# Routed tiles of a gated cross-attention and mixture-of-experts block: the next tile's transpose moves between the halves of the w1 and w3 products, and the output stores are shared by two queues

**Profile.** The page is one execution under the profiler, slowest core; times in us unless marked ns, Lnnn a source line. Parts: engine busy times, 40 slices in busy tenths (PEclk is TensorE's granted clock), DMA queues, the critical chain, the costliest instruction groups (busy, mean ns, idle before and its releaser), DMA issues.

```text
span 909.4 us, 16740 instructions
## 1 busy us (share of the span) xinstructions
PE 787.8 (87%) x4484; PEld 684.9 (75%) x4485; DVE 453.4 (50%) x916; ACT 285.7 (31%) x572; POOL 505.7 (56%) x361
## 2 busy tenths in 40 slices
PE   4455869888995979999999999998899999999991
PEld 3233667666774869998998998997789998888891
DVE  5886868897867553334333333333233333333331
ACT  1426537456351112222222222222132232222220
POOL 1744075083278670250786751776870587978782
PEclk9776969998998979999999999999899999999997
DMA  7448176189133433352566454464552469779999
GB/s 256 152 134 287 47 286 240 56 318 388 38 153 111 183 111 101 93 166 70 153 188 179 147 150 127 142 196 130 162 188 81 126 191 197 164 164 210 215 188 266
DMA packets 68858, 153.54 MB, mean 169 GB/s; under 512 B 6720, under 2 KB 8768, under 8 KB 68832
## 3 DMA queue, kind: packets, MB, share of 16 engines
q0 software_dynamic: 24400, 70.86, 30.0%
q1 hardware_dynamic: 33920, 61.13, 20.7%
q10 hardware_dynamic: 10512, 21.23, 6.4%
HBM read 85.43 MB, written 67.76 MB: 168 GB/s over the span
## 4 chain that ended last, share of the span: by engine, by line
PE 59%; DVE 12%; POOL 12%; DMA 4%; ACT 4%; issue 4%; ACTq 2%; POOLq 0%; SPq 0%; DVEq 0%
PE bank L600 32%; PE bank L617 14%; POOL ring_lo L436 4%; DMA wa<-in_ctx_dram 3%; PE bank L1013 3%; PE bank L608 3%; POOL acc L570 3%; PE bank L625 2%; PE bank L710 2%; POOL dispatched L474 2%; DVE amax L1454 2%; POOL ring_hi L434 2%; PE bank L728 1%; ACTq L1163 1%; DVE xa L1447 1%
## 5 line engine op out<-in xcount | busy, mean ns | idle before, releaser
L600 PE MATMUL bank<-ring_hi,xr_hi 128*128 x632 | 170.4, 351 | 16.3 <-DVE xr_lo L1917 16.3
L600 PE MATMUL bank<-ring_lo,xr_hi 128*128 x632 | 156.2, 329 | 0.0
L600 PE MATMUL bank<-ring_hi,xr_lo 128*128 x632 | 155.8, 328 | 0.0
L434 POOL CAST ring_hi<-raw 128x1408 fp32r<-128x1408 f32 x34 | 47.0, 1382 | 169.6 <-PE bank L600 158.6
L600 PEld LDWEIGHTS bank<-ring_hi,xr_hi 128*128 128x128 f32 x632 | 107.1, 193 | 40.3 <-issue 40.2
L1069 ACT ACTIVATE ht_hi<-bank 128x384 fp32r<-128x384 f32 x95 | 46.7, 492 | 281.1 <-PE bank L608 281.1
L1926 DVE TENSOR_TENSOR ht_lo<-bank,ht_hi 128x384 fp32r<-128x384 f32 x79 | 44.1, 558 | 170.7 <-ACT ht_hi L1069 170.6
L617 PE MATMUL bank<-ring_hi,ht_hi 112*128 (+3 forms) x285 | 120.4, 422 | 3.6 <-DVE ht_lo L1926 1.3
L600 PEld LDWEIGHTS bank<-ring_lo,xr_hi 128*128 128x128 f32 x632 | 113.6, 192 | 0.0
L600 PEld LDWEIGHTS bank<-ring_hi,xr_lo 128*128 128x128 f32 x632 | 113.5, 192 | 0.0
L570 POOL DMA_INDIRECT acc<-expert_out,out_row x64 | 99.6, 1556 | 24.7 <-issue 24.7
(11 more groups left out here) (181 smaller groups left out, 1295.9 us busy)
## 6 DMA issues: line engine op xcount, KB each, us to landing
raw<-in_L_ffn_w_routed_dram POOLq DMA_DIRECT2D x32, 704.0 KB, 4.9
x_in<-dispatched SPq DMA_DIRECT2D x79, 264.0 KB, 2.9
expert_out<-zero_rows ACTq DMA_DIRECT2D x9, 2304.0 KB, 19.2
expert_out<-y_out SPq DMA_DIRECT2D x79, 256.0 KB, 2.9
raw<-in_L_ffn_w_routed_dram POOLq DMA_DIRECT2D x16, 448.0 KB
dispatched<-zero_rows SPq DMA_DIRECT2D x1, 4224.0 KB, 27.6
acc<-in_x_dram SPq DMA_DIRECT2D x4, 1024.0 KB, 11.4
wa<-in_fside_BxS2xS_dram SPq DMA_DIRECT2D x4, 1024.0 KB, 6.7
```

The costliest lines, as they stand in the source:

```text
L434: g.tensor_copy(hi, raw13[:, :, m, :]).then_inc(s[rounded], 1)
L600: last = mm(outs[m], half[:, c * P:(c + 1) * P], ring13(w, slot_at, c, m), start=(c == 0 and half is x_hi and w is ring13_hi), stop=(c == ...
```

**Old kernel.**

| | before |
|---|---|
| median of 3 runs | 913.25 us (912.56 to 913.78) |
| the profiled execution: its own time | 911.14 us |
| its span, first to last instruction | 909.4 us |
| mean granted TensorE clock | 0.944 of full speed |
| TensorE busy (matmuls) | 787.8 us, 87% of the span |
| GpSimd busy | 505.7 us, 56% |
| VectorE, ScalarE busy | 453.4 us (50%), 285.7 us (31%) |

**Task.**

```
x = x + tanh(g_xattn) * xattn(layernorm(x), gate_up, down)    # int8-like SmoothQuant expert per batch row
n = layernorm(x)                                              # 2048 tokens of 512
scores = sigmoid(n @ gate_w.T) + gate_b                       # 16 experts
weights, indices = top_k(scores, 4); weights /= weights.sum(-1)
shared = silu(n @ w1_shared) * (n @ w3_shared) @ w2_shared
h = silu((n @ w1_routed[e]) * (n @ w3_routed[e]))             # 512 -> 352, for each expert e
routed = sum over the 4 chosen e of weights[e] * (h @ w2_routed[e])   # 352 -> 512
out = x + tanh(g_ffn) * (shared + routed)
```

**Change tried.** The order of a step changes on three engines, and the end on two queues. TensorE transposes tile t+1 directly behind the transpose of the gated rows, ahead of the second half of the products. ScalarE copies `xr_hi` of t+1 ahead of `h1` of t, VectorE makes `xr_lo` of t+1 (with the routing weight) ahead of the product of t. The eight even output tiles are stored from ScalarE's queue behind its last step, the eight odd ones from SyncE's queue behind its last `store_tile`; each store waits only for the gathers of its own tile. SyncE waits for the stores of `y_out` behind its output stores.

```diff
@@ sync
+            for t in range(1, TT, 2):
+                sp.wait_ge(tile_gathered[t], 16 * TOPK)
+                sp.dma_start(out_rows[t], acc_tile(t)).then_inc(s["out_stored"], 16)
             for k in range(2):
                 sp.wait_ge(y_stored[k], 16 * ((TILES + 1 - k) // 2))
-            for t in range(TT):
-                sp.wait_ge(tile_gathered[t], 16 * TOPK)
-                sp.dma_start(out_rows[t], acc_tile(t)).then_inc(s["out_stored"], 16)
             sp.wait_ge(s["out_stored"], 16 * TT)
@@ tensor, tile_step
                     hidden_t(h3[1 - k], bank[6]).then_inc(s["d_t"], 1)
+                if not fixed or t + 1 < TILES:
+                    load_t(t + 1, 1 - k)
                 if not fixed or t < TILES:
                     hidden(xr_hi[k], xr_lo[k], slot_at, *hbank[k],
                            chunks=range(KC // 2, KC)).then_inc(s["d_h"], 1)
-                if not fixed or t + 1 < TILES:
-                    load_t(t + 1, 1 - k)
@@ scalar, tile_step
-                if not fixed or t < TILES:
-                    act.wait_ge(s["d_h"], t + 1)
-                    copy(h1[k][:, :], [bank[4], bank[0]][k][:, 0:H]).then_inc(s["d_h1"], 1)
                 if not fixed or t + 1 < TILES:
...
                     copy(xr_hi[1 - k][:, :], bank[3 - k][:, :]).then_inc(s["xr_hi_s"], 1)
+                if not fixed or t < TILES:
+                    act.wait_ge(s["d_h"], t + 1)
+                    copy(h1[k][:, :], [bank[4], bank[0]][k][:, 0:H]).then_inc(s["d_h1"], 1)
@@ scalar, behind the last step
+            for t in range(0, TT, 2):
+                act.wait_ge(tile_gathered[t], 16 * TOPK)
+                act.dma_start(out_rows[t], acc_tile(t)).then_inc(s["out_stored"], 16)
@@ vector, tile_step
+                if not fixed or t + 1 < TILES:
+                    low_rows(t + 1, 1 - k)
                 if not fixed or t < TILES:
                     dve.wait_ge(s["d_h1"], t + 1)
                     v.tensor_tensor(h1[k][:, :], h1[k][:, :], [bank[5], bank[1]][k][:, 0:H],
                                     ALU.mult).then_inc(s["d_prod"], 1)
-                if not fixed or t + 1 < TILES:
-                    low_rows(t + 1, 1 - k)
```

**Outcome.**

| | before | after |
|---|---|---|
| median of 4 runs | 912.90 us (911.47 to 913.78) | 901.84 us (900.27 to 902.85) |
| profiled execution: its own time, span | 911.14, 909.4 us | 900.27, 898.6 us |
| mean granted TensorE clock | 0.944 | 0.942 |

What follows compares the result with a forecast made beforehand. TensorE, waiting for `xr_lo` each step, was taken to bound the kernel, then GpSimd's queue, with full DMA engines at the end. Terms -3.8 and -2.4 took 6.2 off 913.25: 907.0 us, forecast 905.5 to 908 (0.55), wider range 903.5 to 910.5.

Steps and rivals of the forecast that it cites:

- the wait ahead of `add_rows(3)`: GpSimd's idle 2.94 us before the last sixteen gathers, against 0.30 between gathers; forecast to go whole, 2.6 us.
- the tail: From the start of the last gather to the end of the span; not forecast apart from the 2.4 us at the end.
- The end: Last gathers and output stores: 2.4 us less, near the room left in DMA engines full at 1.05; bounds 1.0 and 5.4.
- The last sixteen gathers: GpSimd's queue near the end: the stores it waits for come 6.9 us earlier, so these gathers are issued 6.4 earlier.
- Rival 3: At the end, the DMA engines carry more and the wait counts in full: -3.8 - 5.4, so 904.0 us; chance 0.10.
- Up to 714 us: Everything before GpSimd's last queue: shorter steps, tile 1 and later slots sum to -3.8 us; bounds +0.9 and -6.2.
- The step: TensorE's steady step near 500 us: `xr_lo` arrives earlier, so 6.77 us instead of 6.86, 0.09 gained a step.
- The slots: Weight-slot fills start 0.44 us later in their step, counting at both crossings to GpSimd: +0.9 us.
- The late steps: Steps between 816.34 and 853.47 us: 6.77 us instead of 7.43, eight of them 5 us less.
- the wait at the last expert's first tile: TensorE arrives before that expert's weights, waits some 4 us and restarts at half clock, which costs 1.9 us.
- What was costed at nothing: In the step: less cover for the silu, `ht_lo`'s changed order, and `load_t` waiting for `x_in` 1.95 us earlier; no cost.
- The second rival's rule: At the end, issuing queues share 16 DMA engines, so stores add only the empty us: 908.4 us; that rival's chance 0.22.

Runs made afterwards that it cites:

- after_again: The changed kernel with no edit, profiled and timed anew; 902.77 us, ratio 0.9898 to the kernel before.
- e6: The changed kernel with every tile of `y_out` stored twice, the second copy into a scratch tensor nobody reads; 905.85 us, ratio 0.9919.
- e1: The changed kernel with the output stores of the kernel before (one queue, behind the wait for the stores of `y_out`); 902.45 us, ratio 0.9898.
- e3: The kernel before with only TensorE's transposes of the next tile moved between the halves; 939.11 us, ratio 1.0286.
- e7: The changed kernel with TensorE's transposes of the next tile back behind the second half; 901.86 us, ratio 0.9878.
- e9: The kernel before with only ScalarE's register load for `xr_hi` moved ahead of its wait for `d_h` and the copy `h1`; 905.87 us, ratio 0.9927.
- e4: The changed kernel with all sixteen output stores on SyncE's queue, each behind its own gathers, ahead of the wait for `y_out`; 903.53 us, ratio 0.9896.
- e10: The kernel before with only SyncE's wait for the stores of `y_out` moved behind its sixteen output stores; 910.38 us, ratio 0.9991.

**Why the prediction was wrong.**

The direction was right, and so were the steady step's length, the slots and the wait that went. The size of the end was not, nor what had held the step. Here the terms stand beside what the two profiled executions of the changed kernel took less than the profiled execution before, us read from the timelines (sums taken before rounding):

| | forecast | after | after_again |
|---|---|---|---|
| up to the first half of tile 2 | -0.5 | -2.2 | 0.0 |
| 40 steps, tile 2 to tile 42 | -3.6 | -4.2 | -4.2 |
| tile 42 to the first gather of `add_rows(1)` | +0.3 | +0.2 | +0.4 |
| sum there | -3.8 | -6.1 | -3.8 |
| the wait ahead of `add_rows(3)` | | -2.7 | -2.0 |
| the tail | | -2.0 | -2.8 |
| wait and tail together | -2.4 | -4.6 | -4.8 |
| span | -6.2 | -10.8 | -8.6 |

**The step that failed is "The end".** It let the wait's 2.6 us and the tail together give 2.4, because the DMA engines were taken as full at a share of 1.05. They gave 4.6 and 4.8 in the two executions. Two readings were wrong in it.
- The share was taken as a limit. e6 put 13% more bytes through the same stretch at 1.07, without slowing the issue of the gathers. Their pace is GpSimd's own issue, 1.55 + 0.30 us for each.
- It wasn't asked what the first output store of before waited for the earlier trace rows. SyncE waited 3.3 us for the last `y_out`, so the end there was TensorE's, not the gathers', and what it waited for was a padded tile. "The last sixteen gathers" had the last expert's stores 6.9 us earlier, and by this wait the end would have followed TensorE. e1 shows it with the stores untouched: 10.4 us earlier, 12.7 from that wait to the end as before. In e3 the same stretch is 12.7 again (923.0 to 935.7), with all of it later.

Rival 3 had the engines carry more, -5.4 for the end (its 2.6 and 2.9 add up to 5.5), which is closer to -4.6 and -4.8; it was given 0.10 because of a share that doesn't speak against it. Its 904.0 is missed by 2.2 us.

**Up to 714 us** the sum was right in the second execution, -3.8, to the tenth, by errors that cancel: a step gained 0.10 rather than 0.09 (6.75 for 6.86), and tile 1 came 0.4 sooner behind tile 0 but tile 0 itself was 0.3 late and the next step 0.1 longer. In the first execution it was 2.3 us more, and nearly all of that lies before tile 2, where TensorE's granted clock stood higher by chance (the rows of the repeat). Against the medians of the kernel before beside them, the medians of the changed kernel, 901.84 and 902.77, are 11.1 and 8.2 us lower, so this part adds between nothing and some 2 us to the miss; the 2.2 to 2.4 us that the end gave more than forecast are there in both executions.

**The step** held in what was claimed (`xr_lo` early, both halves at 1.95, 6.75 for 6.77) and was wrong in what it laid the gain to. The text had `xr_lo` 2.3 us ahead of the next first half by the moved transposes. It ended 2.2 ahead (506.25, 508.45), but e7 has the same step with none of them moved and 0.65 us to spare. What held `xr_hi` was ScalarE's register load behind the wait for `d_h`: e9 moves it alone and has 6.76. Beside the gathers, VectorE's register load counts as well.

**The slots** held. The step in which the first slot was waited for took 10.76 us against 10.31 in the kernel before, 0.45 for 0.44 forecast, and 10.34 in e7, where `d_h` is not behind the transposes. e7 is not measurably faster for it (901.86, ratio [0.9851, 0.9905], to the changed kernel's 902.77, [0.9871, 0.9926], of the same group).

**The late steps, the wait at the last expert's first tile, and the wait ahead of the gathers** held: steps of 6.75 where 6.77 was forecast, a step of 11.30 into that expert's first tile, 4.5 over the steady one, for a wait of about 4; the next one 8.21, 1.5 over, for a half clock put at 1.9; and the 2.6 us gone whole in the first execution (0.30 idle), all but 0.65 in the second.

**What was costed at nothing** stayed so: no wait of the second half for `x_in`, whose landing took 6.1 us in the crowded stretch (5.7 before), and no idle time of L608 (231 instructions from 342 us on) for the silu. ScalarE's stores began at 878.02, 4 us earlier than the 882 of the forecast.

**The second rival's rule**, from the Trainium skill, "DMA: Bandwidth & Descriptors", section "Issuing engines are not separate DMA queues", is borne out for the queues: one queue in place of two costs the tail 0.5 to 1.3 us (e4). It was the conclusion drawn beside it, that the end would therefore give little, which failed, because the start of the output stores hung on TensorE and not on the DMA engines.

What stays open: why the granted clock before tile 2 differs between executions, and whether the wait's place alone (e10) is worth the 0.9 us by which its tail is shorter.

**What to carry to other kernels.**

Ask of the last group of transfers what its first one waited for, and whether anyone needs that, before asking how full the DMA engines are: here SyncE's 3.3 us said that the end was TensorE's, for a tile without a token, and a share of 1.05 stood beside 203 and 404 GB/s alike. When a cross-engine result comes just too late, look at the consumer's list for a register load behind an unrelated wait: moving that load alone gave the whole gain of the quiet steps, while moving TensorE's work gave none, and cost 2.9% without the other two. Once the step is right, the next gain lies outside the loop: spreading VectorE's work ahead of tile 1 was worth some 4 to 6 us (897.60 against 901.86 in e7, 897.15 against 901.84 and 902.77).

**What the hardware showed.**

A register load (`TENSOR_LOAD`) takes 0.28 us near 500 us (e3). Beside the gathers it takes 0.80 on ScalarE and 0.91 on VectorE (e9); on the chain of the kernel before, between 804 and 862 us, the values go from 0.63 to 0.97. The granted clock of the same program differed from one execution to the next in the same stretch, 1.00 against 0.77 between 334 and 340 us, and with it a step of 6.86 or 8.4 us. The output stores alone moved 404 GB/s in the changed kernel at the same DMA share at which gathers, loads and `y_out` together moved 203.
